# Moving five expert visits into the last group, and gating the expert outputs on ScalarE

## The chip, the cores and the metric

The kernel runs on one core of one Trainium2 chip. The metric is the device time of one launch in microseconds, lower being better. Three runs of the kernel before gave a median of 376.41 us (375.04 to 378.02).

## The reference

```python
xn = layernorm(x)                            # x: (2, 1024, 128) float32, eps 1e-5, no scale or shift
out = x + attention(xn) + moe(xn)

# attention: 16 query heads in 4 groups of 4 that share a key and a value head, head size 8,
# rotary embedding on q and k, causal softmax
q = rope(xn @ Wq + bq); k = rope(xn @ Wk + bk); v = xn @ Wv + bv
probs = softmax(where(causal, q @ k.T / sqrt(8), -inf))
attention = (probs @ v) @ Wo + bo

# moe: 8 experts, hidden size 256, each token goes to its best two
topv, topi = top_k(xn @ Wg.T, 2); w = softmax(topv)
h_e = silu(xn @ W1[e].T + b1[e]) * (xn @ W2[e].T + b2[e])
moe = sum over the token's two experts e of w_e * (h_e @ W3[e].T + b3[e])
```

## The kernel before

Attention is worked in eight groups (batch x key head). Each group has 18 pairs of units of 128x512 scores: for the group in hand, TensorE makes them again transposed, ScalarE takes their exponential and TensorE multiplies it by the values; for the next group, five pairs ahead, TensorE makes the scores and VectorE takes their row maxima. Into this order the 39 expert tiles of 128 token rows are woven as "visits": a visit makes the up products of tile j and the down product of tile j-2. The token rows are scattered in DRAM by expert, 129 numbers each (the last names the row to which its output goes), loaded three tiles at a time, and the tile outputs are scattered back by token. A table, `WORK`, gives the pair at which each piece stands, and all engines follow it in that order. The last group has no visits before; in it the two outputs of each token are loaded back, weighted by their shares and added to the residual, and the attention heads are turned and projected.

Of the kernel before, what the change touches and what calls it, by code (L numbers as in the profile page):

```python
# [30 lines left out]
ALU = mybir.AluOpType  # L31
ACT = mybir.ActivationFunctionType
F32 = mybir.dt.float32
I32 = mybir.dt.int32
# [3 lines left out]
P = 128  # L38
B, T, D = 2, 1024, 128
# [4 lines left out]
NTB = B * TB  # L44
# [29 lines left out]
UNITS = 36  # L74
# [57 lines left out]
BATCHES = TILES // BATCH  # L132
assert BATCHES * BATCH == TILES
W_RING, X_RING, Y_RING, H_RING = 5, 4, 4, 3
ROW = D + 1

PV_AT = {0: 8, 1: 9, 3: 0, 5: 1, 6: 2, 8: 3, 10: 4, 12: 5, 14: 6, 16: 7}
VISIT_AT = {1: (4, 7, 9, 11, 15, 17)}  # L140
for _n in range(2, 7):
    VISIT_AT[_n] = (2, 4, 7, 9, 11, 15, 17)
FIRST_ROWS_AT = PAIRS + 2
MAX_AT, OUT_AT = 13, {4: 1, 9: 0}
BIAS_FROM = (NG - 2) * PAIRS + MAX_AT
# [55 lines left out]
assert len(RING_AT) == len(RING)  # L201

FIRST_RING, USUAL_RING, LAST_RING = (2, 3, 0, 1, 4, 5), (2, 3, 4), (2, 3)
LAST_P_BANKS = (0, 1, 4, 6)
RING_BANK, RING_BEFORE, RING_LAST = [], [], {}
for _r in range(len(RING)):
    _banks = FIRST_RING if _r < UNITS else LAST_RING if _r >= RING_AT["out", NG - 2, 1] else USUAL_RING
# [10 lines left out]
SCATTERS = NTB  # L218
SCATTERS_FIRST = 6
SCATTER_AT = {0: 1, 1: 1, 2: 1, 3: 1, 4: 1, 5: 3, 6: 3, 7: 3, 8: 3, 9: 3, 10: 3, 11: 3}  # L220
SUM_AT = {LAST_AT - PAIRS + 8 + _i: _i for _i in range(8)}


def blocks_of(part):

    return (2 * part[0], 2 * part[0] + 2) if part else (0, 4)
# [7 lines left out]
def attention_and_experts(nc, x, pack, const, wa, wd, zrow, out):  # L234
# [5 lines left out]
    with ExitStack() as ctx:  # L240
# [3 lines left out]
        def sem(name):  # L244
            return ctx.enter_context(nc.semaphore(name))
# [128 lines left out]
        blanked = sem("blanked")  # L374
        scattered = [sem(f"scattered{k}") for k in range(2)]
        renamed = sem("renamed")
        own = sem("own")

        stack_loaded = [sem(f"stack_loaded{i}") for i in range(SLOTS)]
# [33 lines left out]

        def p_bank(n, u):

            return bank[LAST_P_BANKS[u % 4]] if n == NG - 1 else bank[u % 2]

        def wait_apart(eng, semaphore, value):

# [6 lines left out]
        def _(sp):  # L426
# [80 lines left out]
            sp.wait_ge(k_stored, 16 * len(PRODUCTS))  # L507
            for m in (1, 2):
                load_stack(m)
            sp.wait_ge(blanked, 2)  # L510
            for i in range(Y_RING):
                n = (TILES - 1 - i) // Y_RING + 1
                sp.dma_start(x_dram.rearrange("(i p) c -> p i c", p=P)[:, i:TILES:Y_RING, :],
# [36 lines left out]
            for what in ((0, 0), (0, 1), (1, 0), (1, 1, 0), (1, 1, 1)):  # L550

                b, i, *part = what
                sp.wait_ge(r_free, RING_AT[("project",) + what] + 1)
                lo, hi = blocks_of(part)
                sp.dma_start(out[b, 512 * i + P * lo:512 * i + P * hi].rearrange("(i p) c -> p i c", p=P),
                             acc[:, TB * b + 4 * i + lo:TB * b + 4 * i + hi, :]).then_inc(stored, 16)
# [4 lines left out]
        def _(pool):  # L561
# [36 lines left out]
            def scatter_outputs(j):  # L598

                pool.wait_ge(y_copied, j + 1)  # L600
                rows = xg[:, j // BATCH % X_RING, j % BATCH, D:ROW].bitcast(I32)
                pool.indirect_dma_start(y_dram, bass.IndirectOffsetOnAxis(ap=rows, axis=0), y[:, j % Y_RING, :], None)\  # L602
                    .then_inc(y_stored[j % Y_RING], 16)

            def name_rows(k):

                return pool.iota(xn[:, :, D:ROW].rearrange("p i o -> p (i o)").bitcast(I32), [[P, NTB]],
                                 base=k * B * T, channel_multiplier=1)

            pool.memset(blank[:, :, 0:D], 0.0).then_inc(blanked, 1)  # L610
            pool.iota(blank[:, :, D:ROW].rearrange("p i o -> p (i o)").bitcast(I32), [[P, Y_RING]], base=TRASH,
                      channel_multiplier=1).then_inc(blanked, 1)
            pool.memset(vt[:, :, :, :], 0.0).then_inc(cleared, 1)
            pool.wait_ge(cleared, 1)
            pool.memset(vt[:, :, :, DH:DH + 1], 1.0).then_inc(cleared, 1)

            name_rows(0).then_inc(renamed, 1)
            pool.memset(ones[:, :], 1.0)
            pool.iota(hundreds[:, :], [[P, NTB]], base=0, channel_multiplier=0, allow_small_or_imprecise_dtypes=True)
            pool.iota(tile_no[:, :], [[1, TILES]], base=0, channel_multiplier=0, allow_small_or_imprecise_dtypes=True)  # L620
# [40 lines left out]
            pool.wait_ge(rows_placed, 1)  # L661
            pool.wait_ge(xn_done, 2)
            pool.wait_ge(xn_on_act, 2)
            pool.wait_ge(blanked, 2 + 16 * Y_RING)
            pool.wait_ge(renamed, 1)
            def scatter_next():

                k, i = divmod(placed[0], SCATTERS)
                if k and not i:
                    pool.wait_ge(scattered[0], 16 * SCATTERS)  # L670
                    name_rows(1).then_inc(renamed, 1)
                    pool.wait_ge(renamed, 2)
                scatter_rows(k, i)
                placed[0] += 1

# [20 lines left out]
        def _(act):  # L696
# [31 lines left out]
            def take_outputs(j):  # L728

                act.wait_ge(down_made, j + 1)  # L730
                if j >= Y_RING:
                    act.wait_ge(y_stored[j % Y_RING], 16 * (j // Y_RING))
                nc.scalar.copy(y[:, j % Y_RING, :], down_bank[:, 0:D]).then_inc(y_copied, 1)

            act.dma_start(cn[:, 0:CONST_FIRST], const[:, 0:CONST_FIRST]).then_inc(ident_loaded, 16)

# [57 lines left out]
        def _(dve):  # L794
# [94 lines left out]

            def sum_outputs(i):  # L890

                if i == 0:
                    dve.wait_ge(r_free, RING_AT["bias", 3] + 1)
                if i % 4 == 0:
                    dve.wait_ge(y_loaded[i // 4], 32)
                for k in range(2):
                    if k:
                        dve.wait_ge(summed, 2 * i + 1)
                    for t in (2 * i, 2 * i + 1):
                        ins = dve.scalar_tensor_tensor(out=acc[:, t, :], in0=y_all[k][:, t, :], scalar=share[:, k, t:t + 1],  # L900
                                                       in1=acc[:, t, :], op0=ALU.mult, op1=ALU.add)
                    ins.then_inc(summed, 1)

            def turn_taken(what):

# [5 lines left out]
            def project_taken(what):  # L911

                _, b, i, *part = what
                lo, hi = blocks_of(part)
                src = ring_take(what)[:, P * lo:P * hi]
                dve.wait_ge(summed, 8 * b + 8)
                dst = acc[:, TB * b + 4 * i + lo:TB * b + 4 * i + hi, :].rearrange("p i c -> p (i c)")
                dve.tensor_tensor(dst, dst, src, ALU.add).then_inc(r_free, 1)

# [136 lines left out]
            def shares(u, last):  # L1056


                if last:
                    dve.wait_ge(own, last)  # L1060
                if u == 1:
                    dve.wait_ge(gate_exp, 1)
                    return own_step(dve.tensor_scalar(gcol[:, 5, :], gcol[:, 3, :], 1.0, None, ALU.add))
                if u == 2:
                    return own_step(dve.reciprocal(gcol[:, 0, :], gcol[:, 5, :]))
                if u == 3:
                    return own_step(dve.tensor_tensor(gcol[:, 1, :], gcol[:, 3, :], gcol[:, 0, :], ALU.mult))
                if u == 4:
                    dve.wait_ge(ones_placed, 1)
                    dve.tensor_scalar(share[:, :, :], gcol[:, 0:2, :], 0.5, None, ALU.mult)  # L1070
                    dve.tensor_tensor(gtmp[:, 0], first_one, col(0), ALU.mult)
                    return own_step(dve.tensor_tensor(gtmp[:, 4], second_one, col(1), ALU.mult))
                dve.tensor_tensor(comb[:, :, :].rearrange("p e i -> p i e"), gtmp[:, 0], gtmp[:, 4], ALU.add)\
                    .then_inc(comb_done, 1)
                return 0
# [59 lines left out]
            for q in range(LAST_AT + 2):  # L1135
                for kind, j, *_ in WORK.get(q - 1, []):
                    if kind == "up":
                        expert_factor(j)
                if score_pair_at(q):
                    m, k = score_pair_at(q)  # L1140
                    for u in (2 * k, 2 * k + 1):
                        score_unit(m, u)
                    if k == PAIRS - 1:
                        group_maxima(m)
                if q in Q1_ROPE_AT:
                    rope_q(1, Q1_ROPE_AT[q], bank[6], bank[7])
                if q in Q1_PART_AT:
                    part_q(1, Q1_PART_AT[q])
                if q in SUM_AT:
                    sum_outputs(SUM_AT[q])  # L1150
                for what in WORK[q]:
                    if what[0] == "x":
                        rows_turned(what[1])
                    elif what[0] == "out":
                        outputs(*what[1:])
                    elif what[0] == "max":
                        maxima_rows(what[1])
                    elif what[0] == "comb":
                        comb_turned(what[1])
                    elif what[0] == "bias":  # L1160
                        bias_taken(what[1])
                    elif what[0] == "turn":
                        turn_taken(what)
                    elif what[0] == "project":
                        project_taken(what)

# [2 lines left out]
        def _(pe):  # L1169
# [55 lines left out]
            def prob_singles(n, p):  # L1225

                slot = n % SLOTS
                for u in (2 * p, 2 * p + 1):
                    if u == 0:
                        pe.wait_ge(m_loaded, 16 * 2 * PARTS * (n + 1))  # L1230
                    if u == 2:
                        pe.wait_ge(r_free, RING_LAST[LAST_P_BANKS[2]] + 1)
                    if u == 3:
                        pe.wait_ge(zz_made, 2 * TILES)
                        pe.wait_ge(factor_made, TILES)
                    pe.wait_ge(exp_done, n * UNITS + max(0, u - 3))
                    for h, j, t0, w, c in P_UNITS[u]:
                        rows = slice(HALF * (h // 2), HALF * (h // 2) + P_ROWS)
                        q0 = h % 2 * T + t0
# [269 lines left out]
```

## Time and profile before

| | before |
|---|---|
| median of 3 runs | 376.41 us (375.04 to 378.02) |
| the profiled execution | 376.68 us |
| its span | 374.9 us |
| PE (TensorE) busy | 295.4 us (79%) |
| PEld (weight loads, beside PE) busy | 144.4 us (39%) |
| DVE (VectorE) busy | 293.6 us (78%) |
| ACT (ScalarE) busy | 223.3 us (60%) |
| POOL (GpSimd) busy | 180.5 us (48%) |
| granted TensorE clock, mean | 0.875 |

The time is that of the launch, the span that of the profiled instructions. Busy shares are means over the whole span; the stages differ, so the rows below are for stretches and single groups.

### The profile page before, as it was taken

Reading aid. Unit: us, or ns where it says so; the run is one execution under the profiler, and the core shown is the slowest. Engines: PE = TensorE matmul, PEld = TensorE weight load, DVE = VectorE, ACT = ScalarE, POOL = GpSimd, SP = SyncE. Lnnn points to the kernel's source line nnn. Section 1 sums busy time; section 2 is a strip of 40 time slices with the busy share of each in tenths; the row PEclk is TensorE's granted clock in tenths of the full one; section 3 lists DMA queues with packets and bytes.
Section 4 is the critical chain, followed back from the end, with each engine's and each line's share of the span. In section 5 each row is a group of like instructions: output and inputs, shape, how many; then the busy total and the mean of one; then the engine's idle time right before and its main releaser. Section 6 shows DMA issues by size and latency. Waiting matters only on the chain.

```text
span 374.9 us, 7819 instructions
## 1 busy us (share of the span) xinstructions
PE 295.4 (79%) x2315; PEld 144.4 (39%) x2315; DVE 293.6 (78%) x976; ACT 223.3 (60%) x495; POOL 180.5 (48%) x280
## 2 busy tenths in 40 slices
PE   0895432388535998999899989998998999898974
PEld 0461200122101353555455535553554455472432
DVE  3788898668882789788988889899989988940592
ACT  1553000146462676788687858876877678736861
POOL 9100300476774236485568537754766486514011
PEclk9985555579685899999999989999999999977999
DMA  8234899411443304274255325441745141000821
GB/s 250 112 115 139 196 125 112 125 36 52 124 138 98 116 3 120 65 194 122 79 142 158 101 82 150 135 120 54 188 111 149 52 122 58 26 2 21 221 56 56
DMA packets 39008, 40.54 MB, mean 108 GB/s; under 512 B 4949, under 2 KB 29013, under 8 KB 38839
## 3 DMA queue, kind: packets, MB, share of 16 engines
q1 hardware_dynamic: 36551, 35.31, 38.0%
q0 software_dynamic: 2272, 4.67, 3.8%
q8 instruction: 19, 0.31, 0.3%
q10 hardware_dynamic: 144, 0.07, 0.2%
q14 instruction: 22, 0.18, 0.2%
HBM read 27.61 MB, written 12.23 MB: 106 GB/s over the span
## 4 chain that ended last, share of the span: by engine, by line
PE 54%; DVE 16%; issue 7%; POOL 7%; ACT 7%; DMA 5%; SPq 1%; DVEq 0%; POOLq 0%; ACTq 0%
PE bank L1258 12%; PE bank L1281 11%; PE bank L1220 9%; PE bank L1193 6%; ACT pt L706 6%; POOL rows_by_expert L595 6%; PE bank L1299 4%; DVE junk L822 3%; DVE mx_a L825 3%; DVE xs L900 2%; PE bank L1268 2%; PE bank L1318 2%; DMA y_second<-outputs_by_token 1%; DVE pt L822 1%; DMA xs<-in_x 1%
## 5 line engine op out<-in xcount | busy, mean ns | idle before, releaser
L706 ACT ACTIVATE pt<-bank 128x512 f32<-128x512 f32 x288 | 156.1, 596 | 106.6 <-PE bank L1220 95.0
L822 DVE CUSTOM_DVE_ANT_0 junk<-bank,cn 128x128 f32<-128x128 f32 (+2 forms) x224 | 97.5, 487 | 21.9 <-PE bank L1193 20.8
L1258 PE MATMUL bank<-pt,vt 128*32 128x512 f32 (+3 forms) x768 | 84.0, 528 | 7.8 <-POOL pt L578 4.3
L825 DVE TENSOR_REDUCE mx_a<-bank 128x1 f32<-128x512 f32 x128 | 82.7, 682 | 5.9 <-PE bank L1193 4.9
L1193 PE MATMUL bank<-ks,qs 48*128 48x512 bf16 (+3 forms) x384 | 62.6, 366 | 24.0 <-DVE mx_a L825 17.7
L578 POOL TENSOR_SCALAR_AFFINE_SELECT pt<-pt 128x512 f32<-128x512 f32 x64 | 40.3, 643 | 74.7 <-ACT pt L706 74.0
L1220 PE MATMUL bank<-qs,ks 51*128 51x512 bf16 (+3 forms) x336 | 51.8, 347 | 18.6 <-ACT pt L706 15.8
L595 POOL DMA_INDIRECT rows_by_expert<-xn,row_i x32 | 31.1, 972 | 36.5 <-DMA rows_by_expert<-blank 27.5
L1281 PE MATMUL bank<-xg_t,w_up 128*128 128x128 f32 x312 | 46.1, 292 | 0.0
L588 POOL TENSOR_TENSOR h_part<-th,wv 128x256 f32<-128x256 f32 x39 | 28.3, 725 | 36.2 <-ACT th L725 35.9
L1220 PEld LDWEIGHTS bank<-qs,ks 51*128 51x128 bf16 x336 | 13.1, 95 | 79.2 <-ACT pt L706 60.0
L1281 PEld LDWEIGHTS bank<-xg_t,w_up 128*128 128x128 f32 x312 | 38.7, 195 | 10.6 <-issue 10.6
L602 POOL DMA_INDIRECT outputs_by_token<-y,xg x39 | 39.3, 1008 | 6.0 <-issue 5.2
L1193 PEld LDWEIGHTS bank<-ks,qs 48*128 48x128 bf16 x384 | 20.2, 99 | 46.6 <-DVE mx_a L825 27.4
L1258 PEld LDWEIGHTS bank<-pt,vt 128*32 128x32 f32 x768 | 17.5, 111 | 37.9 <-issue 30.8
L716 ACT ACTIVATE zz<-bank,w_up 128x128 f32<-128x128 f32 x78 | 24.7, 372 | 10.8 <-PE bank L1281 10.8
L590 POOL TENSOR_TENSOR hh<-h_part,wv 128x256 f32<-128x256 f32 x39 | 28.4, 729 | 3.1
L871 DVE SCALAR_TENSOR_TENSOR wv<-bank,w_up,zz 128x128 f32<-128x128 f32 x78 | 23.6, 344 | 7.2 <-ACT zz L716 6.4
L1299 PE MATMUL bank<-w_down,hh 128*128 128x128 f32 x156 | 24.5, 280 | 0.0
L1299 PEld LDWEIGHTS bank<-w_down,hh 128*128 128x128 f32 x156 | 20.9, 195 | 0.6 <-issue 0.6
L856 DVE RECIPROCAL rl<-bank 128x16 f32<-128x16 f32 x16 | 4.1, 257 | 18.6 <-PE bank L1268 18.5
L725 ACT ACTIVATE th<-zz 128x256 f32<-128x256 f32 x39 | 16.3, 419 | 0.0
(143 smaller groups left out, 289.3 us busy)
## 6 DMA issues: line engine op xcount, KB each, us to landing
w_up<-in_wa SPq DMA_DIRECT2D x39, 258.0 KB, 2.7
w_down<-in_wd SPq DMA_DIRECT2D x39, 128.0 KB, 2.6
q_rows<-q_part SPq DMA_DIRECT2D x12, 256.0 KB, 3.1
qs<-q_rows SPq DMA_DIRECT2D x14, 192.0 KB
xg<-rows_by_expert SPq DMA_DIRECT2D x13, 193.5 KB, 3.4
rows_by_expert<-blank SPq DMA_DIRECT2D x3, 645.0 KB, 15.5
cn<-in_const SPq DMA_DIRECT2D x1, 1796.0 KB, 10.9
ks<-k_rows SPq DMA_DIRECT2D x14, 96.0 KB
```

The source lines that it names most:

```text
L578: ins = pool.affine_select(out=v, in_=v, compare_op=ALU.is_ge, fill=0.0, base=0, pattern=[[0, HPG], [1, P]], channel_multiplier=-1)
L590: pool.tensor_tensor(hh[:, j % H_RING, :, :].rearrange("p f c -> p (f c)"), h_part[:, j % 2, :], w, ALU.add)\
L595: pool.indirect_dma_start(x_dram, bass.IndirectOffsetOnAxis(ap=row_i[:, k, i:i + 1], axis=0), xn[:, i, :], None).then_inc(scattered[k], 16)
L602: pool.indirect_dma_start(y_dram, bass.IndirectOffsetOnAxis(ap=rows, axis=0), y[:, j % Y_RING, :], None)\
L706: nc.scalar.activation(pt[:, g % 4, at:at + 512], p_bank(n, u)[:, :], ACT.Exp).then_inc(exp_done, 1)
L822: ins = dve.tensor_tensor_reduce(left[:, c:c + w], src, cnc("mask")[:, 512 - w:512], 1.0, MASKED, ALU.add, ALU.max, dst)
L825: ins = dve.tensor_reduce(dst, src, AX_X, ALU.max)
L1193: mm = pe.matmul(d[:, c:c + w], qs[rows, slot, q0:q0 + P], ks[rows, slot, s0:s0 + w], start=True, stop=True)
L1220: mm = pe.matmul(p_bank(n, u)[:, c:c + w], ks[rows, slot, j * P:(j + 1) * P], qs[rows, slot, q0:q0 + w], start=True, stop=True)
L1258: mm = pe.matmul(o_bank[32 * h:32 * (h + 1), t0 - 512 * x:t0 - 512 * x + w], vt[:, n, j, :], pt[:, (n * STEPS + s) % 4, at:at + w], start= ...
L1281: mm = pe.matmul(up_bank[:, P * i:P * (i + 1)], w_up[:, slot, P * i:P * (i + 1)], tok, start=True, stop=True)
L1299: mm = pe.matmul(down_bank[:, 0:D], hh[:, j % H_RING, f, :], w_down[:, j % W_RING, D * f:D * (f + 1)], start=(f == 0), stop=(f == 1))
```

## The change

Rows now have 130 numbers: the last is the token's share of this expert. ScalarE multiplies by it as it takes the down product out of its bank, in place of a plain copy. The outputs that come back are thus summed by plain additions, eight of 128x512 in place of 32 multiply-adds of 128x128. Groups 2 to 6 lose the visit at pair 9, and the last group gets five, at pairs 1, 2, 4, 7 and 9 (three of them with up products, all five with down products). Since bank 6 is then in use by the experts, the last group's exponentials rotate through three banks in place of four. The sums stand behind the last pair, half of them after the last turn of heads; the first three projections no longer wait for them, and the stores do.

```diff
--- before.py
+++ after.py
@@ -132,14 +132,14 @@
 BATCHES = TILES // BATCH
 assert BATCHES * BATCH == TILES
 W_RING, X_RING, Y_RING, H_RING = 5, 4, 4, 3
-ROW = D + 1
+ROW = D + 2
 
 
 
 PV_AT = {0: 8, 1: 9, 3: 0, 5: 1, 6: 2, 8: 3, 10: 4, 12: 5, 14: 6, 16: 7}
-VISIT_AT = {1: (4, 7, 9, 11, 15, 17)}
+VISIT_AT = {1: (4, 7, 9, 11, 15, 17), 7: (1, 2, 4, 7, 9)}
 for _n in range(2, 7):
-    VISIT_AT[_n] = (2, 4, 7, 9, 11, 15, 17)
+    VISIT_AT[_n] = (2, 4, 7, 11, 15, 17)
 FIRST_ROWS_AT = PAIRS + 2
 MAX_AT, OUT_AT = 13, {4: 1, 9: 0}
 BIAS_FROM = (NG - 2) * PAIRS + MAX_AT
@@ -201,7 +201,7 @@
 assert len(RING_AT) == len(RING)
 
 FIRST_RING, USUAL_RING, LAST_RING = (2, 3, 0, 1, 4, 5), (2, 3, 4), (2, 3)
-LAST_P_BANKS = (0, 1, 4, 6)
+LAST_P_BANKS = (0, 1, 4)
 RING_BANK, RING_BEFORE, RING_LAST = [], [], {}
 for _r in range(len(RING)):
     _banks = FIRST_RING if _r < UNITS else LAST_RING if _r >= RING_AT["out", NG - 2, 1] else USUAL_RING
@@ -218,7 +218,8 @@
 SCATTERS = NTB
 SCATTERS_FIRST = 6
 SCATTER_AT = {0: 1, 1: 1, 2: 1, 3: 1, 4: 1, 5: 3, 6: 3, 7: 3, 8: 3, 9: 3, 10: 3, 11: 3}
-SUM_AT = {LAST_AT - PAIRS + 8 + _i: _i for _i in range(8)}
+
+SUM_AT = {LAST_AT: (0, 1)}
 
 
 def blocks_of(part):
@@ -374,6 +375,7 @@
         blanked = sem("blanked")
         scattered = [sem(f"scattered{k}") for k in range(2)]
         renamed = sem("renamed")
+        shared = sem("shared")
         own = sem("own")
 
         stack_loaded = [sem(f"stack_loaded{i}") for i in range(SLOTS)]
@@ -413,7 +415,7 @@
 
         def p_bank(n, u):
 
-            return bank[LAST_P_BANKS[u % 4]] if n == NG - 1 else bank[u % 2]
+            return bank[LAST_P_BANKS[u % 3]] if n == NG - 1 else bank[u % 2]
 
         def wait_apart(eng, semaphore, value):
 
@@ -507,7 +509,7 @@
             sp.wait_ge(k_stored, 16 * len(PRODUCTS))
             for m in (1, 2):
                 load_stack(m)
-            sp.wait_ge(blanked, 2)
+            sp.wait_ge(blanked, 3)
             for i in range(Y_RING):
                 n = (TILES - 1 - i) // Y_RING + 1
                 sp.dma_start(x_dram.rearrange("(i p) c -> p i c", p=P)[:, i:TILES:Y_RING, :],
@@ -551,6 +553,7 @@
 
                 b, i, *part = what
                 sp.wait_ge(r_free, RING_AT[("project",) + what] + 1)
+                sp.wait_ge(summed, 4 * b + 2 * i + 2)
                 lo, hi = blocks_of(part)
                 sp.dma_start(out[b, 512 * i + P * lo:512 * i + P * hi].rearrange("(i p) c -> p i c", p=P),
                              acc[:, TB * b + 4 * i + lo:TB * b + 4 * i + hi, :]).then_inc(stored, 16)
@@ -598,23 +601,24 @@
             def scatter_outputs(j):
 
                 pool.wait_ge(y_copied, j + 1)
-                rows = xg[:, j // BATCH % X_RING, j % BATCH, D:ROW].bitcast(I32)
+                rows = xg[:, j // BATCH % X_RING, j % BATCH, D:D + 1].bitcast(I32)
                 pool.indirect_dma_start(y_dram, bass.IndirectOffsetOnAxis(ap=rows, axis=0), y[:, j % Y_RING, :], None)\
                     .then_inc(y_stored[j % Y_RING], 16)
 
             def name_rows(k):
 
-                return pool.iota(xn[:, :, D:ROW].rearrange("p i o -> p (i o)").bitcast(I32), [[P, NTB]],
+                pool.tensor_copy(xn[:, :, D + 1:ROW].rearrange("p i o -> p (i o)"), share[:, k, :]).then_inc(renamed, 1)
+                return pool.iota(xn[:, :, D:D + 1].rearrange("p i o -> p (i o)").bitcast(I32), [[P, NTB]],
                                  base=k * B * T, channel_multiplier=1)
 
             pool.memset(blank[:, :, 0:D], 0.0).then_inc(blanked, 1)
-            pool.iota(blank[:, :, D:ROW].rearrange("p i o -> p (i o)").bitcast(I32), [[P, Y_RING]], base=TRASH,
+            pool.memset(blank[:, :, D + 1:ROW], 0.0).then_inc(blanked, 1)
+            pool.iota(blank[:, :, D:D + 1].rearrange("p i o -> p (i o)").bitcast(I32), [[P, Y_RING]], base=TRASH,
                       channel_multiplier=1).then_inc(blanked, 1)
             pool.memset(vt[:, :, :, :], 0.0).then_inc(cleared, 1)
             pool.wait_ge(cleared, 1)
             pool.memset(vt[:, :, :, DH:DH + 1], 1.0).then_inc(cleared, 1)
 
-            name_rows(0).then_inc(renamed, 1)
             pool.memset(ones[:, :], 1.0)
             pool.iota(hundreds[:, :], [[P, NTB]], base=0, channel_multiplier=0, allow_small_or_imprecise_dtypes=True)
             pool.iota(tile_no[:, :], [[1, TILES]], base=0, channel_multiplier=0, allow_small_or_imprecise_dtypes=True)
@@ -661,15 +665,17 @@
             pool.wait_ge(rows_placed, 1)
             pool.wait_ge(xn_done, 2)
             pool.wait_ge(xn_on_act, 2)
-            pool.wait_ge(blanked, 2 + 16 * Y_RING)
-            pool.wait_ge(renamed, 1)
+            pool.wait_ge(blanked, 3 + 16 * Y_RING)
+            pool.wait_ge(shared, 1)
+            name_rows(0).then_inc(renamed, 1)
+            pool.wait_ge(renamed, 2)
             def scatter_next():
 
                 k, i = divmod(placed[0], SCATTERS)
                 if k and not i:
                     pool.wait_ge(scattered[0], 16 * SCATTERS)
                     name_rows(1).then_inc(renamed, 1)
-                    pool.wait_ge(renamed, 2)
+                    pool.wait_ge(renamed, 4)
                 scatter_rows(k, i)
                 placed[0] += 1
 
@@ -730,7 +736,8 @@
                 act.wait_ge(down_made, j + 1)
                 if j >= Y_RING:
                     act.wait_ge(y_stored[j % Y_RING], 16 * (j // Y_RING))
-                nc.scalar.copy(y[:, j % Y_RING, :], down_bank[:, 0:D]).then_inc(y_copied, 1)
+                nc.scalar.activation(y[:, j % Y_RING, :], down_bank[:, 0:D], ACT.Copy,
+                                     scale=xg[:, j // BATCH % X_RING, j % BATCH, D + 1:ROW]).then_inc(y_copied, 1)
 
             act.dma_start(cn[:, 0:CONST_FIRST], const[:, 0:CONST_FIRST]).then_inc(ident_loaded, 16)
 
@@ -889,17 +896,16 @@
 
             def sum_outputs(i):
 
-                if i == 0:
-                    dve.wait_ge(r_free, RING_AT["bias", 3] + 1)
-                if i % 4 == 0:
-                    dve.wait_ge(y_loaded[i // 4], 32)
+                if i % 2 == 0:
+                    dve.wait_ge(y_loaded[i // 2], 32)
+                dst = acc[:, 4 * i:4 * i + 4, :].rearrange("p i c -> p (i c)")
                 for k in range(2):
                     if k:
                         dve.wait_ge(summed, 2 * i + 1)
-                    for t in (2 * i, 2 * i + 1):
-                        ins = dve.scalar_tensor_tensor(out=acc[:, t, :], in0=y_all[k][:, t, :], scalar=share[:, k, t:t + 1],
-                                                       in1=acc[:, t, :], op0=ALU.mult, op1=ALU.add)
-                    ins.then_inc(summed, 1)
+                    else:
+                        dve.wait_ge(r_free, RING_AT[("project", i // 2, i % 2) if i < 3 else ("bias", 3)] + 1)
+                    dve.tensor_tensor(dst, dst, y_all[k][:, 4 * i:4 * i + 4, :].rearrange("p i c -> p (i c)"), ALU.add)\
+                        .then_inc(summed, 1)
 
             def turn_taken(what):
 
@@ -913,7 +919,10 @@
                 _, b, i, *part = what
                 lo, hi = blocks_of(part)
                 src = ring_take(what)[:, P * lo:P * hi]
-                dve.wait_ge(summed, 8 * b + 8)
+                if part:
+                    dve.wait_ge(summed, 8)
+                else:
+                    dve.wait_ge(r_free, RING_AT["bias", 3] + 1)
                 dst = acc[:, TB * b + 4 * i + lo:TB * b + 4 * i + hi, :].rearrange("p i c -> p (i c)")
                 dve.tensor_tensor(dst, dst, src, ALU.add).then_inc(r_free, 1)
 
@@ -1067,7 +1076,7 @@
                     return own_step(dve.tensor_tensor(gcol[:, 1, :], gcol[:, 3, :], gcol[:, 0, :], ALU.mult))
                 if u == 4:
                     dve.wait_ge(ones_placed, 1)
-                    dve.tensor_scalar(share[:, :, :], gcol[:, 0:2, :], 0.5, None, ALU.mult)
+                    dve.tensor_scalar(share[:, :, :], gcol[:, 0:2, :], 0.5, None, ALU.mult).then_inc(shared, 1)
                     dve.tensor_tensor(gtmp[:, 0], first_one, col(0), ALU.mult)
                     return own_step(dve.tensor_tensor(gtmp[:, 4], second_one, col(1), ALU.mult))
                 dve.tensor_tensor(comb[:, :, :].rearrange("p e i -> p i e"), gtmp[:, 0], gtmp[:, 4], ALU.add)\
@@ -1147,7 +1156,8 @@
                 if q in Q1_PART_AT:
                     part_q(1, Q1_PART_AT[q])
                 if q in SUM_AT:
-                    sum_outputs(SUM_AT[q])
+                    for i in SUM_AT[q]:
+                        sum_outputs(i)
                 for what in WORK[q]:
                     if what[0] == "x":
                         rows_turned(what[1])
@@ -1161,6 +1171,9 @@
                         bias_taken(what[1])
                     elif what[0] == "turn":
                         turn_taken(what)
+                        if what == ("turn", 1, 1, 1):
+                            for i in (2, 3):
+                                sum_outputs(i)
                     elif what[0] == "project":
                         project_taken(what)
 
@@ -1230,10 +1243,7 @@
                         pe.wait_ge(m_loaded, 16 * 2 * PARTS * (n + 1))
                     if u == 2:
                         pe.wait_ge(r_free, RING_LAST[LAST_P_BANKS[2]] + 1)
-                    if u == 3:
-                        pe.wait_ge(zz_made, 2 * TILES)
-                        pe.wait_ge(factor_made, TILES)
-                    pe.wait_ge(exp_done, n * UNITS + max(0, u - 3))
+                    pe.wait_ge(exp_done, n * UNITS + max(0, u - 2))
                     for h, j, t0, w, c in P_UNITS[u]:
                         rows = slice(HALF * (h // 2), HALF * (h // 2) + P_ROWS)
                         q0 = h % 2 * T + t0
```

## Rows read from the trace of the kernel before

**Rows 1.** Windows (start:end length, busy us, clock, DMA share, GB/s): a middle stretch, most of the last group.

```profile
246.00:282.00 36.00, 33.45 (x300) 18.11 (x299) 32.65 (x110) 28.00 (x67) 22.56 (x30) 1.00 0.47 120
...
336.80:367.90 31.10, 25.77 (x216) 10.96 (x216) 14.63 (x43) 21.27 (x42) 7.65 (x11) 0.90 0.37 98
```

**Rows 2.** The page's costliest groups (busy, mean ns | idle before): expert matmuls.

```profile
L1281 PE MATMUL bank<-xg_t,w_up 128*128 128x128 f32 x312 | 46.1, 292 | 0.0
...
L1299 PE MATMUL bank<-w_down,hh 128*128 128x128 f32 x156 | 24.5, 280 | 0.0
```

**Rows 3.** The chain that ended last (start us, us, what), last 30 us.

```profile
345.94 5.51 DMA y_second<-outputs_by_token
...
352.20 1.15 DVE xs L900 x4
...
358.15 0.68 DVE xs L918
...
372.18 0.42 DVE xs L918
```

## Prediction

> In a middle group TensorE sets the pace: it is busy 33.45 of 36 us and VectorE 32.65 [rows 1]. In the last group TensorE is busy 25.77 of 31.1 us and VectorE only 14.63, and VectorE stands in line for the outputs to come back; there the change puts work into idle time.
>
> A visit costs TensorE 46.1/39 = 1.18 us of up products and 24.5/39 = 0.63 us of down products, 1.8 us in all [rows 2]. Groups 2 to 6 each lose one: 9.0 us of TensorE's time. VectorE, also nearly full, loses less of its own, so my estimate is 1.5 us per group, or 7.5 us, to come off.
>
> The last group takes 3 x 1.18 + 5 x 0.63 = 6.7 us more of TensorE. Its idle time is 5.3 us [rows 1], part of which must stay, with one bank less between TensorE and ScalarE: I count 2.5 us longer.
>
> The sums get cheaper, from 1.15 us for four pieces of 128x128 (9.2 us in all) to eight wide additions of at most 0.68 us, 5.4 us [rows 3]. They used to block the turns in the last group; now half of them lies behind the last turn, ahead of the end at 372.6 us, partly under the projection: 1.5 us longer, with the stores crowding behind. The load of the outputs takes 5.51 us [rows 3] and should land before the last pair. Naming the rows with shares puts a further copy ahead of both scatters of rows, in POOL's chain: 0.5 us.
>
> The sum is -7.5 + 2.5 + 1.5 + 0.5 = -3 us, rounded to 373.0 us from 376.4. The strongest way to the other side: VectorE holds the gain of groups 2 to 6 to 0.6 us each (3 us) while the last group grows by nearly all of the 6.7 us; with the 2 us of the other terms that is 5 us more, 381 us.
>
> I predict 373.0 us, with a range of 367 to 379. The chances are 0.45 for faster by over 1%, 0.42 for within 1%, and 0.13 for slower by over 1%.

## The result and the profile after

The change made the kernel slower, by about 1%.

| | before | after |
|---|---|---|
| median | 377.14 us (372.13 to 380.32, 20 runs) | 379.54 us (377.66 to 383.97, 20 runs) |
| ratio to before | 1 | 1.0114, 95% interval 1.0082 to 1.0146 |
| span of the profiled execution | 374.9 us | 377.9 us |

The ratio leaves out, for each kernel, the runs over 1.5% above its fastest, which for the widely spread kernel before is about half of them; so it stands further from 1 than the medians do.

The expert matmuls, in the page's costliest groups after, cost what they did before [rows 2]; the first line is the granted clock in 40 slices (9 is 90% or more of full speed):

```profile
PEclk9985555579665999999999999999999999789995
...
L1291 PE MATMUL bank<-xg_t,w_up 128*128 128x128 f32 x312 | 46.1, 292 | 0.7 <-DVE wv L878 0.7
...
L1309 PE MATMUL bank<-w_down,hh 128*128 128x128 f32 x156 | 24.6, 281 | 2.1 <-POOL hh L593 1.5
```

The kernel can be cut apart at the first exponential of each group. Windows of the kernel before (start:end length, busy us of PE, PEld, DVE, ACT, POOL, granted clock, DMA share, GB/s): group 3, group 5, group 6, the last group up to the end of its last exponential, and the tail from there to the end of the span:

```profile
192.37:228.58 36.21, 34.20 (x293) 17.82 (x291) 31.60 (x107) 27.76 (x66) 22.20 (x30) 0.95 0.43 127
...
264.07:299.31 35.24, 32.76 (x293) 17.34 (x291) 31.65 (x106) 27.83 (x67) 21.91 (x30) 1.00 0.47 122
299.31:338.80 39.49, 37.62 (x314) 21.81 (x316) 29.14 (x99) 26.21 (x62) 21.83 (x29) 0.92 0.17 50
338.80:366.25 27.45, 22.44 (x186) 9.11 (x182) 14.45 (x42) 20.14 (x39) 6.38 (x9) 0.93 0.39 102
366.25:374.90 8.65, 3.88 (x40) 2.52 (x40) 2.15 (x6) 0.59 (x2) 0.64 (x1) 0.92 0.21 60
```

The same stretches after the change [rows 1]:

```profile
189.25:223.72 34.47, 31.40 (x281) 16.03 (x279) 31.17 (x105) 27.09 (x63) 19.72 (x27) 1.00 0.42 112
...
258.18:292.65 34.47, 31.40 (x281) 16.04 (x279) 31.17 (x105) 27.09 (x63) 19.72 (x27) 1.00 0.42 121
292.65:333.69 41.04, 38.82 (x321) 23.27 (x323) 30.16 (x101) 27.06 (x63) 20.86 (x29) 0.92 0.28 80
333.69:364.93 31.24, 27.06 (x230) 14.15 (x222) 8.17 (x18) 24.29 (x54) 16.69 (x22) 1.00 0.31 83
364.93:377.90 12.97, 5.99 (x40) 3.89 (x40) 7.17 (x13) 0.58 (x1) 1.93 (x2) 0.60 0.41 111
```

Groups 2 to 5 took 35.23, 36.21, 35.49 and 35.24 us before and 34.47, 34.47, 34.46 and 34.47 us after: 4.3 us gained in four groups. All of it and more goes back at the end: group 6 is 41.04 - 39.49 = 1.6 us longer, the last group 31.24 - 27.45 = 3.8 us, the tail 12.97 - 8.65 = 4.3 us. The stretch ahead of group 2 was 2.4 us shorter in the profiled execution after, which leaves the 3.0 us by which the spans differ.

The tail in the chain that ended last, after (start us, us, what) [rows 3]:

```profile
363.61 2.22 POOL pt L581 x2
...
365.97 1.80 PE bank L1268 x24
...
368.52 1.10 PE bank L1278 x4
...
371.07 0.42 DVE xT L915
...
371.84 0.69 DVE xs L907
...
372.55 1.30 DVE xs L907 x2
...
373.88 0.70 DVE xs L907
...
374.82 0.60 DVEq L241
```

The masks on POOL, then the last products with the values, then the turns of heads; behind the last turn VectorE makes four wide sums (L907, 371.84 to 374.58 us) before it may take the last projection. In the kernel before it went from that turn to the projection with no sum between.

### The profile page after: what moved, and what is told of

It reads as the page before. It is cut to its first block, busy times and chain, and to the rows that moved or that the text cites. A ratio compares the mean times of both kernels' runs of the same rounds, so it can differ in the third digit from the quotient of the medians.

```text
span 377.9 us, 7803 instructions
## 1 busy us (share of the span) xinstructions
PE 297.4 (79%) x2315; PEld 145.6 (39%) x2315; DVE 291.0 (77%) x952; ACT 225.5 (60%) x495; POOL 182.2 (48%) x283
## 4 chain that ended last, share of the span: by engine, by line
PE 47%; DVE 16%; issue 12%; POOL 11%; ACT 10%; DMA 2%; DVEq 0%; ACTq 0%; POOLq 0%
PE bank L1291 10%; PE bank L1268 9%; ACT pt L712 7%; PE bank L1233 7%; PE bank L1206 7%; POOL rows_by_expert L598 6%; DVE mx_a L832 4%; DVE junk L829 4%; PE bank L1309 4%; POOL pt L581 2%; DVE pt L829 1%; PE bank L1278 1%; DMA xs<-in_x 1%; PE bank L1367 1%; ACT zz L722 1%
## 5 line engine op out<-in xcount | busy, mean ns | idle before, releaser
L1268 PE MATMUL bank<-pt,vt 128*32 128x512 f32 (+3 forms) x768 | 82.5, 518 | 6.2 <-POOL pt L581 6.0
L581 POOL TENSOR_SCALAR_AFFINE_SELECT pt<-pt 128x512 f32<-128x512 f32 x64 | 41.5, 662 | 69.0 <-ACT pt L712 68.3
L829 DVE CUSTOM_DVE_ANT_0 pt<-bank,cn 128x512 f32<-128x512 f32 (+3 forms) x32 | 13.9, 475 | 0.9 <-PE bank L1206 0.9
```

The costliest lines, as they stand in the source:

```text
L581: ins = pool.affine_select(out=v, in_=v, compare_op=ALU.is_ge, fill=0.0, base=0, pattern=[[0, HPG], [1, P]], channel_multiplier=-1)
L829: ins = dve.tensor_tensor_reduce(left[:, c:c + w], src, cnc("mask")[:, 512 - w:512], 1.0, MASKED, ALU.add, ALU.max, dst)
L1268: mm = pe.matmul(o_bank[32 * h:32 * (h + 1), t0 - 512 * x:t0 - 512 * x + w], vt[:, n, j, :], pt[:, (n * STEPS + s) % 4, at:at + w], start= ...
```

## Experiments

All are edits of the changed kernel, so the change's 379.54 us is what they are read against. Each was timed beside the kernel before, whose median was 377.17 us beside the run with only the first four sums cut and 377.77 us beside the others. That kernel spreads widely, so differences between two edits are read from medians and traces, and the ratios only tell whether an edit is faster or slower than before. A place inside a kernel is read from one trace of each.

### All eight sums ahead of the last turns

```diff
-SUM_AT = {LAST_AT: (0, 1)}
+SUM_AT = {LAST_AT: (0, 1, 2, 3)}
...
-                        if what == ("turn", 1, 1, 1):
-                            for i in (2, 3):
-                                sum_outputs(i)
```

> The change, with all eight wide sums placed behind the last pair, in place of four there and four behind the last turn of heads. Theory A (the end pays for sums that stand between the last turn and the last projection, 2.75 us in the trace of the change): VectorE waits 2.2 us for TensorE ahead of the last head outputs, so most of the four sums fit there; the tail from the last exponential's end to the end of the span falls from 13.0 to about 11 us and the time by about 2 us, to 377.5 us. Theory B (the moved visits and the halved TensorE clock set the end; the sums are hidden): within 0.5 us of the change's 379.5 us.

Measured: 378.94 us, ratio to before 1.0077 (1.0043 to 1.0111). Its tail in the windows:

```profile
364.75:376.90 12.15, 5.44 (x40) 3.60 (x40) 7.53 (x13) 0.58 (x1) 1.46 (x2) 0.74 0.51 134
```

The tail is 12.15 us, 0.8 us shorter and not the 2 us that were expected. On VectorE's timeline the sums last until 370.2 us and now hold back the last head outputs, whose products were complete at 368.4 us.

```profile
369.55 0.69 DVE L907 TENSOR_TENSOR xs<-xs,y_second 128x512 f32<-128x512 f32 x1
370.15 0.25 DVE L863 RECIPROCAL rl<-bank 128x16 f32<-128x16 f32 x1
```

So the sums were moved, not hidden. The size that theory A gave was wrong, and the time alone does not tell this kernel from the change (378.94 against 379.54 us, and the intervals overlap).

### All sums cut to a width of 8

```diff
-dve.tensor_tensor(dst, dst, y_all[k][:, 4 * i:4 * i + 4, :].rearrange("p i c -> p (i c)"), ALU.add)
+dve.tensor_tensor(dst[:, 0:8], dst[:, 0:8],
+                  y_all[k][:, 4 * i:4 * i + 4, :].rearrange("p i c -> p (i c)")[:, 0:8], ALU.add)
```

> The change, with each of the eight sums cut from 128x512 to 128x8 elements, all waits kept: most of the experts' outputs is left out of the result. Theory A: the 2.75 us of sums behind the last turn shrink to about 0.5 us, and the masks on POOL that ran beside the first four sums (1.1 us each there, against 0.64 us elsewhere) come back to about 0.64 us, worth 1.2 us more; the tail falls from 13.0 to about 9.5 us, the time to about 376 us, near the kernel before. Theory B: no more than 0.5 us comes off the 379.5 us of the change, and masks stay at 1.1 us.

Measured: 376.14 us, ratio 1.0001 (0.9971 to 1.0030): not to be told from the kernel before. The last group and the tail:

```profile
333.66:364.96 31.30, 27.13 (x230) 14.18 (x226) 7.86 (x19) 24.29 (x54) 16.42 (x22) 1.00 0.29 80
364.96:373.90 8.94, 3.89 (x40) 2.52 (x40) 2.71 (x11) 0.58 (x1) 0.63 (x1) 1.00 0.65 173
```

The last group stays (31.30 us against 31.24), the tail falls from 12.97 to 8.94 us, and the clock in it is 1.00 in place of 0.60. The last three masks took 1.22 and 0.63 us, as theory A says. With visits moved and loads and waits kept, the arithmetic of the sums, and what follows from it, is worth 4.0 us of the tail and 3.4 us of the median.

### Only the first four sums cut

```diff
+wide = 8 if i < 2 else 512
-dve.tensor_tensor(dst, dst, y_all[k][:, 4 * i:4 * i + 4, :].rearrange("p i c -> p (i c)"), ALU.add)
+dve.tensor_tensor(dst[:, 0:wide], dst[:, 0:wide],
+                  y_all[k][:, 4 * i:4 * i + 4, :].rearrange("p i c -> p (i c)")[:, 0:wide], ALU.add)
```

> The change, with only the first four sums (those behind the last pair, beside the last masks on POOL) cut to 128x8 elements, waits kept: half of the experts' outputs is left out of the result; the four sums behind the last turn of heads stay wide. If the collision of these sums with the masks is a cost of its own: the three last masks on POOL take about 1.85 us in place of 3.25, TensorE waits about 1.2 us for them in place of 2.2, its clock stays at the upper level in the tail as it did with all sums cut, and the tail falls from 13.0 to about 11.2 us, the time to about 377.7 us. If it isn't (only the sums on the last turn's path count, with all 4.0 us that cutting every sum took off the tail): the tail stays within 0.5 us of 13.0.

Measured: 379.21 us, ratio 1.0062 (1.0021 to 1.0103). The last group and the tail in the windows:

```profile
338.79:370.06 31.27, 27.07 (x230) 14.16 (x222) 7.92 (x20) 24.32 (x54) 17.03 (x22) 1.00 0.31 80
370.06:380.90 10.84, 3.89 (x40) 2.52 (x40) 4.81 (x11) 0.59 (x1) 0.64 (x1) 0.90 0.54 144
```

The last three masks on POOL's timeline of this kernel (start us, us, engine line op):

```profile
368.73 1.22 POOL L581 TENSOR_SCALAR_AFFINE_SELECT pt<-pt 128x512 f32<-128x512 f32 x2 [2.18 <-ACT pt L712]
370.11 0.64 POOL L581 TENSOR_SCALAR_AFFINE_SELECT pt<-pt 128x512 f32<-128x512 f32 x1 [0.16 <-ACT pt L712]
```

The same three masks after the change, where they run beside the wide sums:

```profile
363.61 3.25 POOL L581 TENSOR_SCALAR_AFFINE_SELECT pt<-pt 128x512 f32<-128x512 f32 x3 [2.19 <-ACT pt L712]
```

And VectorE after the change (one of the sums beside the masks, and one alone; all four beside the masks are shown in the last section):

```profile
364.33 1.00 DVE L907 TENSOR_TENSOR xs<-xs,y_second 128x512 f32<-128x512 f32 x1
...
371.84 0.68 DVE L907 TENSOR_TENSOR xs<-xs,xn 128x512 f32<-128x512 f32 x1
```

The masks take 1.22 + 0.64 us in place of 3.25, TensorE waits 1.23 us ahead of the last products with the values in place of 2.22, and the four turns behind them take 0.63 us in place of 1.09. The tail is 10.84 us: in these traces the collision and what follows from it were 2.1 us of the 4.0, and the four sums on the last turn's path the other 1.9. The span of this execution is 380.9 us because group 2 begins 5.0 us later than after the change, which is no part of this.

The times do not bear this split out. The time was expected to fall by about 1.8 us, to 377.7, and the median fell by 0.3 us, to 379.21, while with all eight sums cut it was 376.14. That the first four sums stretch the masks is shown; how much of the time they cost on average is not.

### The visits put back

```diff
-VISIT_AT = {1: (4, 7, 9, 11, 15, 17), 7: (1, 2, 4, 7, 9)}
+VISIT_AT = {1: (4, 7, 9, 11, 15, 17)}
 for _n in range(2, 7):
-    VISIT_AT[_n] = (2, 4, 7, 11, 15, 17)
+    VISIT_AT[_n] = (2, 4, 7, 9, 11, 15, 17)
```

> The change, with the five visits put back into groups 2 to 6 (none in the last); scaling on ScalarE, wide sums, their places and three banks stay. From the two traces: groups 2 to 5 grow by 0.8 us each at full clock to about 35.2, group 6 shrinks from 41.0 to about 39.5 us, the last group shrinks from 31.2 us to about 26, the tail stays at about 13 us as the sums do. Theory A (visits earn 4 us in the middle, and cost about 6 us in the last two groups): about 377 us, less than the change. Rival (visits earn the 7.5 us that was forecast and the loss is elsewhere): 384 us or more.

Measured: 378.68 us, ratio 1.0068 (1.0031 to 1.0105). Groups 3, 5, 6, the last group and the tail:

```profile
189.44:225.70 36.26, 34.25 (x293) 18.10 (x291) 31.62 (x107) 28.19 (x67) 22.17 (x30) 0.95 0.44 122
...
261.18:296.40 35.22, 32.76 (x293) 17.35 (x291) 31.64 (x106) 28.27 (x66) 21.82 (x30) 1.00 0.45 123
296.40:335.59 39.19, 37.33 (x314) 21.51 (x316) 29.13 (x99) 26.65 (x62) 21.80 (x29) 0.93 0.17 50
335.59:364.14 28.55, 26.10 (x186) 9.97 (x184) 7.22 (x13) 20.35 (x39) 6.38 (x9) 0.80 0.31 79
364.14:376.10 11.96, 4.06 (x40) 2.49 (x40) 5.90 (x12) 0.59 (x1) 1.78 (x2) 0.93 0.32 88
```

Groups 2 to 5 grow back by 4.3 us (35.22, 36.26, 35.48 and 35.22), group 6 shrinks by 1.85 us, the last group by 2.7 and the tail by 1.0. The moved visits earn 4.3 us in the middle and cost 5.5 us in the last two groups and the tail. The time, 378.68 us, is above the forecast 377 and far from the rival's 384. Two parts missed their forecast: the last group is 28.55 us and not 26, with TensorE at the lower clock in it until about 347 us, and the tail is 11.96 us and not 13. In that tail the three masks are stretched as well (3.11 us) and TensorE waits 2.08 us for them, but its clock is 1.00 until it has finished. By time the moved visits are worth nothing clear: 378.68 against 379.54 us, with overlapping intervals.

### The visits and the sums put back

```diff
-SUM_AT = {LAST_AT: (0, 1)}
+SUM_AT = {LAST_AT - PAIRS + 8 + 2 * _i: (_i,) for _i in range(4)}
...
-                        dve.wait_ge(r_free, RING_AT[("project", i // 2, i % 2) if i < 3 else ("bias", 3)] + 1)
+                        dve.wait_ge(r_free, RING_AT["bias", 3] + 1)
...
-                if part:
-                    dve.wait_ge(summed, 8)
-                else:
-                    dve.wait_ge(r_free, RING_AT["bias", 3] + 1)
+                dve.wait_ge(summed, 4 * b + 2 * i + 2)
...
-                        if what == ("turn", 1, 1, 1):
-                            for i in (2, 3):
-                                sum_outputs(i)
```

This is on top of the visits put back.

> As the one with the visits put back, with the wide sums also put back into the last group, one piece at each of pairs 8, 10, 12 and 14; against the kernel before there remain the scaling on ScalarE, the wide additions and three banks. Theory A: the tail falls from about 13 us to about 8.7 us, as in the kernel before; in the last group VectorE waits for the load once, then needs 5.5 us of sums in place of 9.7 us: about 374 us, at or below the kernel before. Theory B (the end isn't set by the sums): within 0.5 us of the run with the visits alone put back.

Measured: 373.72 us, ratio 0.9933 (0.9892 to 0.9975): faster than the kernel before. Group 6, the last group and the tail:

```profile
299.39:339.78 40.39, 38.53 (x314) 21.90 (x316) 29.13 (x99) 26.66 (x62) 21.78 (x29) 0.90 0.16 46
339.78:365.26 25.48, 22.93 (x186) 9.38 (x184) 10.31 (x18) 20.14 (x39) 6.55 (x9) 0.96 0.46 120
365.26:373.90 8.64, 3.89 (x40) 2.52 (x40) 2.15 (x6) 0.59 (x1) 0.63 (x1) 0.93 0.11 30
```

Against the run with the visits alone put back the tail falls from 11.96 to 8.64 us and the last two groups from 67.74 to 65.87 us. The same sums, moved from the end into the last group, are worth 5.0 us of time. By the traces 3.3 us of it is the tail; the rest goes with a last group that ran at a clock of 0.96 in place of 0.80, so it may not be the sums' own.

## Why the prediction was wrong

I forecast 373.0 us (367 to 379), most likely faster. The change measured 379.54 us against 377.14: slower by 1.1% on the ratio (1.0082 to 1.0146). Two large steps failed: the gain from taking visits out of groups 2 to 6, and the price of the sums at the end.

**The main cause of the slower kernel: the sums of the expert outputs stand at the end.** With visits in the last group, the load of the outputs lands only at 363.6 us (351.45 us before), when the last exponentials are being made, and little is left to hide the sums under. With every sum cut from 128x512 to 128x8 elements, and the visits still moved, the kernel took 376.14 us, ratio to before 1.0001 (0.9971 to 1.0030), and its tail, from the last exponential's end to the end of the span, 8.94 us in place of 12.97. With the visits back in groups 2 to 6 and the sums left at the end it took 378.68 us; with the sums moved back into the last group as well, 373.72 us.

**The step that failed most: "7.5 us to come off" groups 2 to 6.** I took 1.5 us for each of the five groups, as each loses a visit. In the traces groups 2 to 5 lost 4.3 us and group 6 grew by 1.6 us: 2.7 us came off in place of 7.5. The last group grew by 3.8 us, so the move of the visits, forecast to bring 7.5 - 2.5 = 5.0 us, cost about 1 us in the groups themselves. The times agree that it brought nothing: 379.54 us with the visits moved, 378.68 us with them put back and the rest of the change kept (intervals overlap). The next three paragraphs take this step apart.

**A miscount: "Groups 2 to 6 each lose one" visit.** True of the slots, not of the work. The last two visits of group 6 before had down products only, as the 39 tiles had run out: group 6 had five up products then and six after. So in place of losing 1.8 us of TensorE it gained one up product (1.18 us) and lost one down product (0.63 us), 0.55 us more. It was forecast 1.5 us shorter and measured 1.6 us longer (39.49 to 41.04). TensorE's timeline after shows a second part of that: the products at 329.67 and 332.18 us run at the lower clock, those at 335.42 and 336.41 us at the upper one.

```profile
329.67 2.07 PE L1291 MATMUL bank<-xg_t,w_up 128*128 128x128 f32 x8
...
332.18 1.06 PE L1309 MATMUL bank<-w_down,hh 128*128 128x128 f32 x4
...
335.42 1.16 PE L1291 MATMUL bank<-xg_t,w_up 128*128 128x128 f32 x8
336.41 0.61 PE L1309 MATMUL bank<-w_down,hh 128*128 128x128 f32 x4
```

The up products of one visit take 2.07 us against 1.16, the down products 1.06 against 0.61. The kernel before also ran at 0.50 here, from 333 to 342 us, but with no up product in that stretch.

**The middle groups: 1.5 us each was too much.** The three that ran at a clock of 1.00 in both traces gained 0.76, 1.03 and 0.77 us; group 3, at 0.95 before and 1.00 after, gained 1.74: 4.3 us in all, against 6.0. A visit was priced at 1.8 us of TensorE, but in group 2 its busy time fell by 1.3 us (32.69 to 31.40) and its idle time rose by 0.5 (2.54 to 3.07). I argued that VectorE, nearly full (31.17 of 34.47 us), keeps the rest. The chain of work that ended last, followed back through group 4, points elsewhere: TensorE's pieces of it fell from 26.7 to 20.7 us, while ScalarE's rose from 2.8 to 5.1, the time marked as issue (the engine waited for nothing that the profile shows) from 1.5 to 3.1, and VectorE's only from 4.7 to 5.5. No run changes one of these alone, so what holds the pace there is not shown.

**The last group: 2.5 us was forecast, 3.8 us measured** (27.45 to 31.24 us). TensorE's busy time there rose by 4.6 us (22.44 to 27.06), and the old sums, which stood in line for the load and held up the turns, went away; how much each counts was not taken apart. The kernel before ran the first 3 us of that group, and a little more, at a clock of 0.50, the changed kernel none of it.

**The second step that failed: "1.5 us longer" for the sums at the end.** It measured 4.3 us (tail 8.65 before, 12.97 after), and cutting the sums took 4.0 off it. I counted only the last four, partly hidden under a projection. They are in line behind the last turn of heads, with nothing beside them: with the first four cut and the last four wide the tail was 10.84 us, with all cut 8.94, so they are worth 1.9 us. The first four, which I took as free, run beside the last three causal masks on POOL and stretch them: 3.25 us against 1.22 + 0.64 us with the first four sums cut. That is 2.1 us of the tail in the two traces (12.97 against 10.84). Of it, 1.3 us is the later end of the last products with the values (2.84 us behind the last exponential in place of 1.54). Most of the rest is two sets of four turns on TensorE at the lower level of its clock, 1.2 GHz (0.50 from 369 us on): the first took 1.10 us in place of 0.64. The times show less: with only the first four cut the median was 379.21 us, 0.3 us below the change.

**The smaller terms.** The price of naming the rows with shares (0.5 us) can't be read here: group 1 began at 119.84 us before and 118.65 us after, but between 118.05 and 120.70 us in five edits of the changed kernel with the same code ahead of it. The wide sums alone are 0.69 us each, as forecast. The load of the outputs, which should have landed before the last pair, landed 0.8 us after VectorE was ready for it. And 376.4 - 3 is 373.4, not the 373.0 that I wrote.

From group 2 on, the measured parts are -4.3 + 1.6 + 3.8 + 4.3 = +5.4 us, where I had -6.0 - 1.5 + 2.5 + 1.5 = -3.5 us for the same parts: 1.7 us of the miss is in groups 2 to 5, 3.1 in group 6, 1.3 in the last group and 2.8 in the tail. The way to the other side that I named gave 381 us, near the time, and its small gain in the middle (3 us) was right; but it had nearly all of 6.7 us in the last group, which grew by 3.8, and 2 us at the end, where it was 4.3. That its sum comes near is in part luck.

What stays open: whether the visits cost or earn a little where they stand now (378.68 against 379.54 us, overlapping intervals); how the price of the sums divides between the two sets of four; and what makes TensorE's clock fall in the tail. It fell there behind a wait of 2.2 us for the masks, but with the visits put back a wait of 2.1 us at the same place was followed by turns of 0.63 us, at the upper level.

## What to carry to other kernels

Work moved into a stretch's idle time also delays everything that waits for its last piece. And what a stretch gives back when work leaves it is not the time of that work: here a visit of 1.8 us took 0.8 to 1.0 us off a group. Price the consumer (here: load, sums, projection, store) at its new place, on its own engine and its neighbours', before the filled idle time is counted as gain. When slots of a schedule are moved, count the work in each slot from the table: the last ones may be half empty. The half of this change that needs no moved visits, ScalarE scaling the outputs and eight wide sums in the last group (with three banks there, which came along), was worth 0.7% (373.72 us, ratio 0.9933, 0.9892 to 0.9975).

## What the runs showed of the hardware that was not expected

An addition on VectorE with both inputs in SBUF and a mask on POOL slow each other: 0.69 us becomes 1.00 to 1.11, 0.64 us becomes 1.08 to 1.18. One by one, the four sums and the three masks at the end of the changed kernel:

```profile
363.60 0.69 DVE L907 TENSOR_TENSOR xs<-xs,xn 128x512 f32<-128x512 f32 x1 [0.78 <-DMA y_second<-outputs_by_token]
363.61 1.18 POOL L581 TENSOR_SCALAR_AFFINE_SELECT pt<-pt 128x512 f32<-128x512 f32 x1 [2.19 <-ACT pt L712]
364.33 1.00 DVE L907 TENSOR_TENSOR xs<-xs,y_second 128x512 f32<-128x512 f32 x1
364.75 1.08 POOL L581 TENSOR_SCALAR_AFFINE_SELECT pt<-pt 128x512 f32<-128x512 f32 x1
365.25 1.11 DVE L907 TENSOR_TENSOR xs<-xs,xn 128x512 f32<-128x512 f32 x1
365.78 1.08 POOL L581 TENSOR_SCALAR_AFFINE_SELECT pt<-pt 128x512 f32<-128x512 f32 x1
366.40 1.00 DVE L907 TENSOR_TENSOR xs<-xs,y_second 128x512 f32<-128x512 f32 x1
```

The Trainium skill, "SBUF — State Buffer", section "SBUF: two separate sides", says that the two engines share a port pair, that a VectorE operation with two SBUF inputs contends for it with a POOL operation that reads SBUF, and that whichever starts first holds it for the whole instruction. The trace agrees: the two engines take turns, and each of the six operations behind the first ends 0.50 to 0.54 us after the one before it on the other engine (364.29, 364.79, 365.33, 365.83, 366.36, 366.86, 367.40 us). A pair therefore passes in about 1.04 us, less than the 0.64 + 0.69 = 1.33 us of the two alone: some 0.15 us of each overlaps the other. With every sum cut to 128x8, an addition beside a mask took 0.55 us, until the mask's end, and 0.17 us without one. The DMA was not the reason: with the first four sums cut the same loads ran beside the masks, at the same 290 GB/s, and the masks took their usual time.

Between these traces, group 1 differs most where its code is the same: it took 36.02 us at a granted clock of 0.96 with all sums put together, 36.13 at 0.96 after the change, and 39.12 at 0.84 in the run with the first four sums cut. From group 2 on, that run's middle groups took 34.46 to 34.48 us like the others.
